# Attention: rows of queries and keys stacked by DMA through DRAM and a staging tile, in place of products with a constant matrix

**Profile.** The page is one execution under the profiler, slowest core; times in us unless marked ns, Lnnn a source line. Parts: engine busy times, 40 slices in busy tenths (PEclk is TensorE's granted clock), DMA queues, the critical chain, the costliest instruction groups (busy, mean ns, idle before and its releaser), DMA issues. The chain is left out here.

```text
span 1520.3 us, 31454 instructions
## 1 busy us (share of the span) xinstructions
PE 1366.4 (90%) x8188; PEld 1076.5 (71%) x8189; DVE 856.1 (56%) x2394; ACT 705.8 (46%) x1879; POOL 549.3 (36%) x636
## 2 busy tenths in 40 slices
PE   4989998999999999999167999999788899999998
PEld 3876665777777777777145676777566789999997
DVE  6969981333333333333446667666648576666666
ACT  2433333444444444444044677776756444444443
POOL 1002554333333333332566656776253111111110
PEclk8967998999999999999668999999989999999999
DMA  4025103777575656743432121221120000000000
GB/s 104 0 83 140 35 11 111 219 213 228 176 210 174 190 161 200 218 118 96 128 112 80 47 66 43 63 63 39 37 83 22 8 15 15 15 14 14 14 7 15
DMA packets 98384, 136.40 MB, mean 90 GB/s; under 512 B 19899, under 2 KB 82307, under 8 KB 98275
## 3 DMA queue, kind: packets, MB, share of 16 engines
q1 hardware_dynamic: 55315, 61.41, 13.5%
q0 software_dynamic: 15456, 48.62, 11.9%
q10 hardware_dynamic: 27504, 25.05, 4.8%
HBM read 103.01 MB, written 32.01 MB: 89 GB/s over the span
## 5 line engine op out<-in xcount | busy, mean ns | idle before, releaser
L1232 PE MATMUL ps<-wgu,xT 128*128 (+1 forms) x892 | 308.1, 469 | 2.3 <-ACT xT L1015 1.0
L762 POOL DMA_INDIRECT xg<-n_rows,idx x191 | 180.7, 946 | 291.6 <-DVE wS L2046 197.7
L1232 PE MATMUL ps<-wdn,hT 88*128 (+1 forms) x892 | 227.6, 380 | 1.4 <-ACT hT L1025 0.8
L2196 DVE TENSOR_REDUCE nmx<-ps 128x1 f32<-128x333 f32 x256 | 127.1, 497 | 136.5 <-PE ps L1232 136.0
L1232 PEld LDWEIGHTS ps<-wgu,xT 128*128 128x128 f32 x892 | 154.9, 193 | 54.0 <-issue 5.1
L1110 ACT ACTIVATE pD<-ps,nmx 128x333 f32<-128x333 f32 x256 | 139.0, 545 | 96.9 <-DVE nmx L2196 86.0
L2049 DVE TENSOR_TENSOR hC<-sg,ps 128x176 f32<-128x176 f32 x191 | 64.4, 337 | 180.0 <-ACT sg L1066 179.6
L1232 PEld LDWEIGHTS ps<-wdn,hT 88*128 88x128 f32 x892 | 153.0, 190 | 15.2 <-ACT yC L1020 1.0
L2052 DVE COPY hT<-ps 88x256 f32<-88x256 f32 x191 | 80.3, 421 | 131.0 <-PE ps L1318 130.3
L779 POOL DMA_INDIRECT yg<-y_rows,slotG x128 | 123.1, 962 | 78.5 <-issue 30.3
L1524 PE MATMUL ps<-ident,pD 128*128 128x128 f32 x768 | 129.8, 279 | 23.1 <-DVE pT L2202 22.6
(11 more groups left out here) (304 smaller groups left out, 3044.2 us busy)
## 6 DMA issues: line engine op xcount, KB each, us to landing
y_rows<-yC ACTq DMA_DIRECT2D x191, 128.0 KB
wgu<-in_wgu SPq DMA_DIRECT2D x64, 352.0 KB
wdn<-in_wdn SPq DMA_DIRECT2D x64, 176.0 KB
xg<-n_rows,idx POOLq DMA_INDIRECT x191
kraw<-in_kD SPq DMA_DIRECT2D x8, 308.0 KB, 2.8
x<-in_x SPq DMA_DIRECT2D x4, 512.0 KB, 5.1
n_rows<-nB SPq DMA_DIRECT2D x4, 512.0 KB, 3.4
xg<-n_rows SPq DMA_DIRECT2D x16, 128.0 KB, 2.1
```

What stands on the lines that cost most here:

```text
L762: pool.indirect_dma_start(out=xg[:, b % XS, :], out_offset=None, in_=n1_rows, in_offset=bass.IndirectOffsetOnAxis(ap=idx[:, b:b + 1], axis ...
L1232: return pe.matmul(o, lhsT, rhs, start=start, stop=stop, **kw)
L2196: dve.tensor_reduce(nmx[:, k:k + 1], ps[:, score_bank(k), 0:NK1], AX, ALU.max, negate=True).then_inc(d_mx, 1)
```

**Starting point.**

| what | value |
| --- | --- |
| median of 3 executions | 1520.0 us (1517.77 to 1523.51) |
| the profiled execution: its time, its span | 1522.05 us, 1520.3 us |
| busy over the span: TensorE, its weight loads, VectorE, ScalarE, GpSimd | 90%, 71%, 56%, 46%, 36% |
| attention's first and last score product start | 781.8 us, 1192.7 us |
| 946 to 997 us: TensorE, VectorE, ScalarE, GpSimd busy | 47.74, 35.88, 37.63, 33.61 us of 51, clock 1.00 |
| 946 to 997 us: products with `place` | 32, 5.83 us busy |
| 781 to 844 us: TensorE busy | 44.59 us of 63, clock 0.84 |
| 850 to 1150 us: TensorE's wait for the copy to `qP` | 5.3 us in 12 times |

**Task.**

```python
qkv = (x @ w_qkv.T).reshape(B, N, 3, H, D).transpose(2, 0, 3, 1, 4)
q, k, v = (qkv[0], qkv[1], qkv[2])
extra_k, extra_v = (kv[0], kv[1])
k = jnp.concatenate([extra_k, k], axis=2)
v = jnp.concatenate([extra_v, v], axis=2)
attn = jnp.einsum('bhnd,bhmd->bhnm', q * scale, k).astype(jnp.float32)
attn = jax.nn.softmax(attn, axis=-1).astype(dtype)
out = jnp.einsum('bhnm,bhmd->bhnd', attn, v)
return out @ w_proj.T + b_proj
```

**Change tried.** The products with `place` and the copies from PSUM go. For each batch the high and low tiles of the keys (m = 0) and of the queries (m = 1) are stored to DRAM, and loaded from there, with rows in their places, into a staging tile `kqS`: per kind and per half c of the heads, six loads of 16 partitions x 4 x 256 elements. ScalarE copies from `kqS` to `kM` (one copy per half) and to `qP` (two per half, of 64 partitions each). The copies stand at steps 11, 12 and 16 of the batch before, the last at step 1 of the batch itself. The constant matrix and its two loads and casts go; the clearing of `qP`, and a new one of `kqS`, move into the stage before, and the loads on SyncE get another order.

```diff
-        UNITS = 4 + HP1
+        UNITS = 4
+        K_PARTS, Q_PARTS = ((0, 2), (1,)), ((0, 1), (2,))
+        KQ_LOAD, KQ_STORE, KQ_COPIES = 16 * 2 * NPART, 16 * 2, 2 * DC
+        KQ_AT, FIRST_KQ_AT = ((11, 0), (12, 1), (16, 2)), ((20, 0), (21, 1), (25, 2))
+        LAST_KQ_AT = 1
...
+            def store_kq(b, m):
+                sp.wait_ge(d_ea, UNITS * b + RESTS[m] + 1)
+                sp.wait_ge(d_el, len(RESTS) * b + m + 1)
+                if b:
+                    sp.wait_ge(d_kl[1], KQ_LOAD * (2 * b - 1 + m))
+                for x, src in enumerate((kqh, kql)):
+                    sp.dma_start(kq_rows[m, x], src[:, m, :, :].bitcast(F32)).then_inc(d_kst, 16)
...
+            def load_kq(b, m, c):
+                n = KQ_COPIES * b + DC * m + c
+                if n < DC:
+                    sp.wait_ge(d_zero, ZERO_PIECES)
+                after(sp, d_kc, n - DC + 1)
+                sp.wait_ge(d_kst, KQ_STORE * (2 * b + m + 1))
+                for x, parts in enumerate((K_PARTS, Q_PARTS)[m]):
+                    for part in parts:
+                        for e in range(2):
+                            at = e * P // 2 + part * DH1
+                            sp.dma_start(kqS[at:at + DH1, c, :, :], kq_part(m, x, e)[:, c, :, :]).then_inc(d_kl[c], 16)
...
-            load_raw(0)
-            load_raw(1)
-            load_ctx(0, 0)
-            load_ctx(1, 1)
+            load_keys(0)
+            load_values(0)
+            load_values(1)
...
+            load_raw(0)
+            load_raw(1)
+            load_keys(1)
+            for m in range(2):
+                store_kq(0, m)
+                for c in range(DC):
+                    load_kq(0, m, c)
             for b in range(BATCH):
...
+                if b + 1 < BATCH:
+                    store_kq(b + 1, 0)
+                    load_kq(b + 1, 0, 0)
+                    load_kq(b + 1, 0, 1)
...
+            def d_rows(b, r, n):
+                m, c = divmod(n, DC)
+                act.wait_ge(d_kl[c], KQ_LOAD * (2 * b + m + 1))
+                pairs_of = slice(c * NPAR, (c + 1) * NPAR)
+                if m == 0:
+                    i = act.copy(kM[:, r, pairs_of, NKEY:NK1], kqS[:, c, :, :])
                 else:
-                    m, p = rows_of(j)
-                    if m:
-                        for h in range(2):
-                            rows = slice(h * (P // 2), (h + 1) * (P // 2))
-                            i = act.copy(qP[rows, p:p + 2, h, :], ps[rows, bank, :].rearrange("p (c n) -> p c n", c=DC))
-                    else:
-                        i = act.copy(kM[:, r, p:p + 2, NKEY:NK1], two)
-                i.then_inc(d_ea, 1)
+                    after(act, d_s, STEPS * (b - 1) + (c + 1) * STEPS // DC)
+                    for h in range(2):
+                        rows = slice(h * (P // 2), (h + 1) * (P // 2))
+                        i = act.copy(qP[rows, pairs_of, h, :], kqS[rows, c, :, :])
+                i.then_inc(d_kc, 1)
...
             for j in range(UNITS):
                 d_unit(0, 0, j)
+            for n in range(KQ_COPIES):
+                d_rows(0, 0, n)
...
-                    for e in range(2):
-                        p = p0 + e
-                        o = ps[:, bank, e * SEQ:(e + 1) * SEQ]
-                        mm(o, place[:, 2 - 2 * m, p % NPAR, :], kqh[:, m, p // NPAR, :], True, False)
-                        last = mm(o, place[:, 3 - 2 * m, p % NPAR, :], kql[:, m, p // NPAR, :], False, True)
...
-                if k % (TB * HG1) == 0:
-                    pe.wait_ge(d_ea, UNITS * b + U_ROWS + 2 * (k // (TB * HG1)) + 2)
+                if k % (STEPS // DC) == 0:
+                    pe.wait_ge(d_kc, KQ_COPIES * (b + 1) - (k == 0))
```

More of the change, by code:

```diff
@@ L32 @@
 NG1 = H1 // HG1
-UNITS = 4 + HP1
+UNITS = 4
+NPART = 3
 NK1 = NKEY + SEQ
@@ L108, in bass_flamingo @@
         y_rows = dram("y_rows", (NRUN * P, D))
+        kq_rows = dram("kq_rows", (2, 2, P, DC, SEQ))
         nE_rows = dram("nE_rows", (BATCH, P, DC * SEQ))
@@ L196, in bass_flamingo @@
             wqkv = s("wqkv", [P, DC, 3 * D])
-            place = s("place", [P, 4, NPAR, P], F32R)
+            kqS = s("kqS", [P, DC, NPAR, SEQ])
             klow = s("klow", [P, 1])
@@ L336, in bass_flamingo @@
             sem(n) for n in ("d_s", "d_mx", "d_exp", "d_pt", "d_eva", "d_evd", "d_pv", "d_au", "d_rec", "d_rx", "d_den", "d_att", "d_pr", "d_x"))
+        d_kst, d_kc = sem("d_kst"), sem("d_kc")
+        d_kl = [sem(f"d_kl{c}") for c in range(DC)]
         e_in, e_st, e_sel = (sem(n) for n in ("e_in", "e_st", "e_sel"))
@@ L405, in bass_flamingo @@
         CK = 3
-        UNIT_AT = ((1,), (3, 4), (7, 8), (11, 12), *((k,) for k in range(14, 30, 2)))
-        FIRST_UNIT_AT = ((10,), (12, 13), (16, 17), (20, 21), *((k,) for k in range(22, 30)))
-        U_K, U_Q, U_V, U_ROWS = 1, 2, 3, 4
+        UNIT_AT = ((1,), (3, 4), (7, 8), (11, 12))
+        FIRST_UNIT_AT = ((10,), (12, 13), (16, 17), (20, 21))
+        U_K, U_Q, U_V = 1, 2, 3
+        K_PARTS, Q_PARTS = ((0, 2), (1,)), ((0, 1), (2,))
+        KQ_LOAD, KQ_STORE, KQ_COPIES = 16 * 2 * NPART, 16 * 2, 2 * DC
+        KQ_AT, FIRST_KQ_AT = ((11, 0), (12, 1), (16, 2)), ((20, 0), (21, 1), (25, 2))
+        LAST_KQ_AT = 1
+        ZERO_PIECES = 6
         RESTS = (U_K, U_Q)
@@ L417, in unit_needs @@
         def unit_needs(j):
-            return -1 if j < U_K else U_K - 1 if j < U_ROWS else U_Q if rows_of(j)[0] else U_K
+            return -1 if j < U_K else U_K - 1
         VALUES_AFTER = 2
@@ L429, in last_in_bank @@
             return k - AHEAD if k >= AHEAD else max(n for n in range(STEPS) if n % AHEAD == k) - STEPS
-        def rows_of(j):
-            is_q = 1 - (j - U_ROWS) % 2
-            return 1 - is_q if j >= UNITS - 2 else is_q, 2 * ((j - U_ROWS) // 2)
         REC_AT, COPY_AT, DEN_AT, ATT_AT = 0, 3, 5, 6
@@ L440, in bass_flamingo @@
         PROJ_AT, RES_AT = ((6, 7), (9, 10)), (8, 11)
-        E_VE_AT, E_POW_AT, E_RSTD_AT, E_NORM_AT = 12, 16, 18, (19, 20)
+        E_VE_AT, E_POW_AT, E_RSTD_AT, E_NORM_AT = 12, 14, 18, (19, 20)
         E_TURN_AT, E_COPY_AT, E_LOGITS_AT, E_TAKE_AT = (22, 24), (23, 25), 26, 27
@@ L589, in load_raw @@
                 after(sp, r_done, k - 1)
[L590 to L595, removed]
+                if k < 4:
+                    src = A["w13"][k // DC].rearrange("(c p) n -> c p n", p=P)[k % DC]
+                elif k < 8:
+                    src = A["aw2"].rearrange("(g c p) n -> g p c n", p=P, g=4)[k - 4]
@@ L596, in load_raw, with load_keys @@
                 else:
-                    src = A["b13"][k - 10]
+                    src = A["b13"][k - 8]
                 dst = wraw[:, k % 2, :]
-                sp.dma_start(dst.rearrange("p (c n) -> p c n", c=2) if 6 <= k < 10 else dst, src).then_inc(r_ld[k % 2], 16)
-            def load_ctx(b, r):
+                sp.dma_start(dst.rearrange("p (c n) -> p c n", c=2) if 4 <= k < 8 else dst, src).then_inc(r_ld[k % 2], 16)
+            def load_keys(b):
                 after(sp, d_ck, CK * b)
@@ L603, in load_ctx, with load_values @@
                 sp.dma_start(kraw[:], A["kD"][b]).then_inc(d_ctx, 16)
-                if not (isinstance(b, int) and b < 2):
+            def load_values(b):
+                if b >= 2:
                     sp.wait_ge(d_pv, H1 * (b - 1))
-                sp.dma_start(v1[0:NKEY, r, 0, :, :], A["ctx"][b][:, D:2 * D].rearrange("k (h d) -> k h d", h=H1)).then_inc(d_cv[r], 16)
+                sp.dma_start(v1[0:NKEY, b % 2, 0, :, :], A["ctx"][b][:, D:2 * D].rearrange("k (h d) -> k h d", h=H1)).then_inc(d_cv[b % 2], 16)
@@ new lines, in store_kq, with kq_part @@
+            def store_kq(b, m):
[5 more added lines that the diff above has]
+                    sp.dma_start(kq_rows[m, x], src[:, m, :, :].bitcast(F32)).then_inc(d_kst, 16)
+            def kq_part(m, x, e):
+                return kq_rows[m, x].rearrange("(g e d) c n -> e d c g n", e=2, d=DH1)[e]
@@ L628, in _ @@
                 sp.dma_start(nwP[:, c:c + 1], A["nw"][c * P:(c + 1) * P].rearrange("(p o) -> p o", o=1)).then_inc(ld_e, 16)
-            load_raw(2)
-            load_raw(3)
+            load_raw(0)
[5 more added lines that the diff above has]
+                    load_kq(0, m, c)
             for b in range(BATCH):
-                if b + 2 < BATCH:
-                    load_ctx(b + 2, b % 2)
-                if b == BATCH - 3:
+                if b == BATCH - 2:
+                    sp.wait_ge(k_red, 2 * NT)
                     load_raw(4)
                     load_raw(5)
[L637 to L640, removed]
                 if b == BATCH - 1:
@@ L644, in _ @@
                     load_nT(1)
+                if b + 2 < BATCH:
+                    load_keys(b + 2)
+                if b + 1 < BATCH:
+                    store_kq(b + 1, 0)
+                    load_kq(b + 1, 0, 0)
+                    load_kq(b + 1, 0, 1)
+                if b == BATCH - 3:
+                    load_raw(2)
```

(71 more changed lines are left out.)

**Forecast.** The prediction took TensorE to set the pace in the attention stage's steady batches, with ScalarE close to the next bound. From 1520 us, 27 kept and 13 lost at the start gave 1506 us, range 1491 to 1520.

**Effect.** Slower: a run takes 1.0% more time than it did.

The changed kernel takes 1535.71 us (median of 10 executions, 1532.43 to 1540.59), the kernel before, run beside it, 1520.88 us (1516.31 to 1523.51). The ratio is 1.0102, with a 95% interval of 1.0084 to 1.0119: it is slower by 1.0%.

A forecast was written before the change was run, and what follows sets the result against it.

The forecast's parts named there:

- at most 37 us: Attention stage, seven batches that prepare a successor: the most that dropped constant-matrix products and TensorE's waits for copies could free.
- 27 us are kept: Attention batches: of at most 37 us freed on TensorE, 27 us stay, since ScalarE now waits in order for loads.
- The start, put at 13 us: Ahead of the first batch: nothing hides the DRAM round trip, so 13 us are lost with TensorE idle.
- eight groups of products: TensorE, per batch: eight groups of four constant-matrix products go, 0.55 us each, so 4.4 us.
- waits behind them: TensorE, per batch: its waits for the copies out of the bank go too, about 0.9 us.
- 51 us for a steady batch: Steady attention batches: scores start about 51 us after those of the batch before, with TensorE busy 48 us.
- ScalarE's work hardly changes: ScalarE, per batch: twelve copies, 6.9 us, become six with twice the elements, at most 1.15 us apiece.
- The strongest way to slower: Steady batches: loads land about 2 us late at each of three copies, ScalarE stalls, the 27 us go; about 1536 us.
- The chain: Start: store keys, twelve loads, store queries, twelve loads, landing 2.8 us, two last copies 2 us; ends about 796.5.
- twelve loads: Start, SyncE's queue: issuing the loads of keys, and again of queries, takes 4.0 us each time.
- A store and its landing: Start: storing the keys takes 3.4 us, and storing the queries 3.4 us.
- one other load ahead of it in SyncE's order: Start: the second keys load precedes the stores and goes out near 776.8, without the 2.02 us of casts.

**Why the prediction was wrong.**

It was said that the time would fall from 1520 to 1506 us: dropping the products with the constant matrix frees at most 37 us, 27 of them are kept, and the trip through DRAM ahead of the first batch costs 13. Measured were 1535.7 us against 1520.9.

The step that failed is that 27 us are kept. The batches, from the first exponential to the last, take 407.2 us and took 409.4: 2.2 us were kept, and that is about 25 of the 29 us between forecast and measurement. The start, put at 13 us, cost 17.3 between the two traces, about the rest.

The main cause of the slower time is two losses of about the same size; without either alone the kernel would be faster than before. One is the first batch's trip through DRAM, which nothing hides: with that trip left out alone the kernel takes 1511.9 us, 23.9 us less than the changed one. The other is that in the later batches ScalarE stood in its own way: with all transfers in place, but ScalarE's copies three to five steps later and its pairs of copies split over two steps, the kernel takes 1512.2 us, 23.5 us less.

- **What the change frees was sized too high for the steady batches, and the total that seems to bear it out is luck.** The forecast had 4.4 us of TensorE per batch for eight groups of products, and 0.9 us of waits behind them. With both losses taken away (no trip in the first batch, later and split copies) the kernel takes 1492.9 us, 29.0 us below the kernel before, and 27 were to be kept. But in the traces batches 1 to 5 give only 9.6 us of this (232.2 for 241.8), 1.9 us each. With later and split copies alone TensorE is busy 3.1 us less per batch, not 4.4, and a batch is 2.3 us shorter. Most comes from batch 6 (45.5 us for 60.6), which the forecast did not name. The forecast also took 51 us for a steady batch; five take 241.8, 48.4 us each. No term of its sum hangs on that.

- **"ScalarE's work hardly changes" was right as a sum and misled as an argument.** Eight copies of 0.575 us and four of 0.587 became six of 1.04 to 1.05, 6.3 us for 6.9. But ScalarE takes its work in order. Where a load has not landed, the exponentials behind the copy wait: 0.44, 1.20 and 2.26 us at the three copies of one steady batch. With the copies moved later, these waits are gone and batches 1 to 5 take 238.5 us instead of 251.6. And two copies in a row hold up the exponentials and the copies for TensorE by 2.1 us even where nothing is waited for: TensorE stood idle for 2.16 us behind such a pair, its clock fell to the lower of its two levels (1.2 GHz), and the score product behind it took 0.84 instead of 0.42 us. With the pairs split too, the same five batches take 230.5 us. The Trainium skill, page "TensorE: Matmul & The Clock Gate", section "Architectural detail: the array is 16× 32×32, not 1× 128×128", says that ScalarE's queue is strictly first in, first out; that is what the rows show.

- **The strongest way to slower was named, with a time of 1536 us, and came about in its mechanism; that the number fits is in part luck.** 13 us were to be lost at the start and the 27 were to go by waits of about 2 us for loads at each of ScalarE's three copies. Of what the later batches lost, 10.2 us came back when the copies stood later, which are those waits, and 13.3 more when the pairs were split (7.9 of them in batches 1 to 5 of the traces), which is the length of the copies and was not foreseen. The start cost more than 13 us, batches 1 to 5 are 9.8 us longer than in the kernel before, and batches 0 and 6 are 4.7 and 9.1 us shorter, which made up for it.

- **Contention of the new transfers was not the cause in the steady batches.** With the copies later the DMA engines move 114 GB/s in a steady stretch, 109 in the changed kernel, and the batches are as short as with no transfers at all (238.5 and 239.9 us for batches 1 to 5). For batch 6 (48.9 and 46.1 us) this is open.

- **The start was sized too small: 13 us were said, the first exponential came 17.3 us later (beside 3.3 us that this execution had lost ahead of 116 us), and by the run without the trip it is worth 23.9.** The chain was the right one: keys stored, twelve loads, queries stored, twelve loads, last copies. From the issue of the keys load ahead of it, it was put at 19.6 us and took 25.3 to the first exponential. A store and its landing were put at 3.4 us and took 4.3 and 4.2; twelve loads were put at 4.0 us by the issue of a plain load (0.33 us) and took 5.5 and 5.7, at 0.46 to 0.48 us each; and a table load of 1.28 us between the last copy and the first exponential was left out. The last landing (put at 2.8 us) took 1.8, and the last two copies took 2.1 as said. The comparison with the time before left out, too, that the start would have gained 4.7 us if the rows had been there: without the trip the first exponential is at 780.1, in the kernel before it is at 784.8. About a third of the loss, 8.1 us, is not the trip itself but one other load ahead of it in SyncE's order, which waits for GpSimd; with that load behind the rows the kernel takes 1527.6 us. The prediction had seen that load and counted it in.

- **One gain came from where none was expected.** Batch 6, where GpSimd splits the weights of the part that follows, took 60.6 us and takes 51.5. In the kernel before GpSimd waited 17.4 us at its start for a load of weights, and TensorE 5.5 us in one place for what GpSimd does behind the splits; in the changed kernel, with another order of the loads, neither wait is there. This was read from the traces and not tried by itself. Without it the change would look worse still: batches 1 to 5 lost 9.8 us.

On the transfers, the Trainium skill, page "DMA: Bandwidth & Descriptors", section "Anatomy of one DMA — SWDGE (gpsimd) path", gives, for transfers that GpSimd issues, a fixed cost of about 2.0 us and the bytes over 436 GB/s; by that a store of 256 KB is an estimated 2.6 us. The stores here are issued by SyncE, which that section does not speak of; their medians to landing, from 850 to 1100 us, are 2.5 and 2.7 us. The Trainium skill, page "DMA: Bandwidth & Descriptors", section "Issuing engines are not separate DMA queues", calls the time to issue a DMA usually small beside the DMA itself. For one DMA the trace agrees, 0.46 us to issue and about 2 us more until ScalarE goes on; but twelve in a row on one queue took 5.5 us, the longest term of the chain.

**What to carry to other kernels.**

Here work taken off the busiest engine was only worth what the engines that feed it could use: look at what stands, in program order, between one hand-over and the next on the engine that takes the work over, its longest single block and its waits, not at its busy sum. A trip through DRAM did not show in the length of the steady batches once the copies behind it stood late enough (238.5 us for five, 239.9 without any trip), and it cost its whole chain where there was no other work; the first turn of a loop deserves its own sum, with the issue of every transfer in it, and with what is queued ahead. Where transfers are many and small, the time to issue them on one queue can be the longest term, as it was here. And where a total agrees with a forecast, look which part of the kernel it came from.

**What the runs showed of the hardware.**

- TensorE's clock fell to half behind idle times of 2.16 and 0.52 us, and the products that started from 971.23 to 974.02 us ran at that level (granted clock 0.50); behind idle times of 0.97 and 0.39 us at the same place it did not.
- Twice the bytes in the stage (48 GB/s in batches 1 to 5 before, 104 after) did not lengthen the transfers that were there before by much: the gathers' median to landing went from 2.8 to 3.0 us, the keys' load from 2.7 to 2.8.
- A load of 64 KB in 1 KB rows takes SyncE's queue 0.46 us to issue (5.49 us for twelve), a plain load of 308 KB 0.33 us.
